# Second convolution and routing of a two-layer conv and mixture-of-experts network: other steps for the links of two norms

**Profile.** How to read it: one execution, slowest core, us unless ns; L and a number is a source line. 1 busy time by engine, 2 the same in 40 slices (tenths; PEclk the granted TensorE clock), 3 DMA queues, 4 the chain that set the end, 5 groups by cost and what they waited for, 6 DMA issues and landing times. The chain is left out here.

```text
span 1364.7 us, 26463 instructions
## 1 busy us (share of the span) xinstructions
PE 1086.2 (80%) x6194; PEld 857.1 (63%) x6194; DVE 930.4 (68%) x3628; ACT 642.2 (47%) x1379; POOL 739.2 (54%) x719
## 2 busy tenths in 40 slices
PE   1499422499999998999389889789879679999982
PEld 0499412388887887989255555455545368888872
DVE  5766344388666675665366767667776588888897
ACT  1456334355555543444434745555654425555441
POOL 0233336567777777654440663663663776666652
PEclk9999855599999998999689989889989779999996
DMA  9243153322222224221610121121110223333498
GB/s 203 84 115 111 31 175 88 81 66 77 75 79 74 76 76 159 84 69 48 188 51 1 48 61 36 38 67 38 29 30 17 63 77 94 92 93 93 115 247 246
DMA packets 100984, 119.24 MB, mean 87 GB/s; under 512 B 29041, under 2 KB 81712, under 8 KB 99950
## 3 DMA queue, kind: packets, MB, share of 16 engines
q1 hardware_dynamic: 68031, 70.36, 20.1%
q0 software_dynamic: 20928, 40.15, 9.9%
q10 hardware_dynamic: 11887, 7.12, 1.9%
HBM read 67.55 MB, written 46.27 MB: 83 GB/s over the span
## 5 line engine op out<-in xcount | busy, mean ns | idle before, releaser
L637 POOL DMA_INDIRECT routed<-r_xn,r_slot x160 | 176.3, 1102 | 201.7 <-DVEq L626 158.7
L1170 POOL DMA_INDIRECT routed<-r_xn,r_slot x160 | 157.9, 987 | 80.4 <-issue 59.2
L1284 POOL DMA_INDIRECT answers<-c_x x152 | 150.8, 992 | 81.0 <-ACT c_x L1277 52.4
L1633 POOL DMA_INDIRECT answers<-c_c x152 | 146.6, 965 | 87.5 <-issue 65.0
L2058 PE MATMUL c_pz<-c_c,down 116*120 116x512 f32 (+1 forms) x392 | 193.3, 609 | 0.0
L1268 PE MATMUL r_ps_xy<-w,c_x 128*128 x1216 | 165.8, 280 | 22.9 <-DVE e_xl L1225 22.3
L1268 PEld LDWEIGHTS r_ps_xy<-w,c_x 128*128 128x128 f32 x1216 | 148.9, 193 | 32.2 <-issue 31.5
L1258 DVE COPY c_x<-r_ps_ht 128x512 f32<-128x512 f32 x152 | 104.3, 686 | 62.9 <-PE r_ps_ht L1250 61.1
L2032 PE MATMUL c_py<-c_xh,gl 121*116 121x512 f32 (+1 forms) x196 | 118.5, 604 | 30.1 <-DVE c_xl L2171 22.3
L1277 ACT ACTIVATE c_x<-r_ps_xy,c_x 128x128 f32<-128x128 f32 x152 | 55.7, 367 | 147.1 <-PE r_ps_xy L1268 145.4
L2181 DVE SCALAR_TENSOR_TENSOR c_c<-c_a 116x1024 f32<-116x1024 f32 (+1 forms) x60 | 76.9, 1281 | 67.6 <-ACT c_a L2119 66.5
(11 more groups left out here) (274 smaller groups left out, 2836.5 us busy)
## 6 DMA issues: line engine op xcount, KB each, us to landing
answers<-answers SPq DMA_DIRECT2D x23, 480.0 KB, 4.4
c_c<-routed SPq DMA_DIRECT2D x159, 66.0 KB
c_w<-in_w SPq DMA_DIRECT2D x26, 393.8 KB, 3.7
c_x<-routed SPq DMA_DIRECT2D x152, 66.0 KB
routed<-r_xn,r_slot POOLq DMA_INDIRECT x320, 2.4
c_x<-in_xh SPq DMA_DIRECT2D x4, 1170.0 KB, 8.5
w1l<-in_w SPq DMA_DIRECT2D x2, 2048.0 KB, 10.3
out<-x ACTq DMA_DIRECT2D x16, 240.0 KB
```

The costliest lines, as they stand in the source:

```text
L637: ro.nc.gpsimd.indirect_dma_start(ro.xs, bass.IndirectOffsetOnAxis(ap=ro.slot[0:px, q, c:c + 1], axis=0), ro.xn[0:px, q, k, t, :], None).t ...
L1170: ro.nc.gpsimd.indirect_dma_start(ro.xs, bass.IndirectOffsetOnAxis(ap=ro.slot[0:px, q, c:c + 1], axis=0), ro.xn[0:px, q, k, t, :], None).t ...
L1284: ex.nc.gpsimd.indirect_dma_start(ex.ys, bass.IndirectOffsetOnAxis(ap=ex.dest[:, slot:slot + 1], axis=0), ex.y[:, slot, :], None).then_inc ...
L1633: ex.nc.gpsimd.indirect_dma_start(ex.ys, bass.IndirectOffsetOnAxis(ap=ex.dest[:, s:s + 1], axis=0), ex.y[:, s, :], None).then_inc(ex.store ...
```

**Old kernel.**

| what | value |
|---|---|
| median of 3 runs | 1369.09 us (1368.41 to 1370.15) |
| the profiled execution's own time | 1366.47 us |
| its span | 1364.7 us |
| mean granted TensorE clock | 0.913 |
| PE busy | 1086.2 us (80%) |
| DVE busy | 930.4 us (68%) |
| POOL busy | 739.2 us (54%) |
| ACT busy | 642.2 us (47%) |

**Computes.**

```
x = x + conv0(ln_c(x))                    # 7 x 7 depthwise
t = tokens(x); t = t + moe0(ln_t(t))      # 8 experts, top 2, silu
x = image(t)
x = x + conv1(ln_c(x))                    # up FIR 2x (58 x 58), bias, leaky 0.2, clip, down FIR
t = tokens(x); t = t + moe1(ln_t(t))      # router logits, top 2 weights, gated experts
```

**Change tried.** Only step numbers, one count and two waits change; the instructions stay. For `lnc` measure and root move one step earlier, scale too, and normalise stays where it was, in a list of its own. For routing root goes from +2 to +3, scale from +3 to +4, normalise from +3 to +5, the copy of the rows from +4 to +6, the turn from +4 to +7, and all behind it three steps later. `AHEAD` goes from 7 to 9. Before each measure DVE now also waits until ACT has applied the previous tile's norm. The parts of the experts' table that DVE makes in turn 3 move by five steps.

```diff
-        AHEAD = 7
+        AHEAD = 9
-        MEASURE, ROOT, SCALE, HIGH, SPLIT = ([ROWS * q - n for q in range(QT)] for n in (8, 6, 5, 4, 3))
+        MEASURE, ROOT, SCALE, NORMALISE, HIGH, SPLIT = ([ROWS * q - n for q in range(QT)] for n in (9, 7, 6, 5, 4, 3))
-        table_at = lambda it, n: n // 3 if isinstance(it, int) and it == ALL - 1 and n % 3 == 2 and n // 3 <= 5 else None
+        table_at = lambda it, n: n // 3 - 2 if isinstance(it, int) and it == ALL - 1 and n % 3 == 1 and 2 <= n // 3 <= 7 else None
...
-                for ig, q in due(it, n, after(7)):
+                for ig, q in due(it, n, after(10)):
                     route_logits(ro, pe, ig, q)
-                for ig, q in due(it, n, after(9)):
+                for ig, q in due(it, n, after(12)):
                     route_ranks(ro, pe, ig, q, tb)
                 for ig, p in pair(it, n - LAG):
                     down(ig, p)
-                for ig, q in due(it, n, after(4)):
+                for ig, q in due(it, n, after(7)):
                     route_turn(ro, pe, ig, q)
...
-                for ig, q in due(it, n, after(2)):
+                for ig, q in due(it, n, after(3)):
                     norm_root(ro.norm, act, ig, q)
-                for ig, q in due(it, n, after(4)):
+                for ig, q in due(it, n, after(6)):
                     route_copy_rows(ro, act, ig, q)
+                for ig, q in due(it, n, after(8)):
+                    route_copy_turned(ro, act, ig, q)
+                for ig, q in due(it, n, NORMALISE):
+                    normalise(ig, q)
                 for ig, q in due(it, n, after(5)):
-                    route_copy_turned(ro, act, ig, q)
-                for ig, q in due(it, n, SCALE):
-                    normalise(ig, q)
-                for ig, q in due(it, n, after(3)):
                     route_normalise_by_act(ro, act, ig, q)
-                for ig, q in due(it, n, after(8)):
+                for ig, q in due(it, n, after(11)):
                     route_exponent(ro, act, ig, q)
...
                 need(dve, an.added, g + 1, lnc.beat)
+                need(dve, lnc.applied, g, lnc.beat)
...
                 need(dve, z_added, g + 1, ro.norm.beat)
+                need(dve, ro.norm.applied, g, ro.norm.beat)
...
-                for ig, q in due(it, n, after(3)):
+                for ig, q in due(it, n, after(4)):
                     norm_scale(ro.norm, dve, ig, q)
...
-                for ig, q in due(it, n, after(7)):
+                for ig, q in due(it, n, after(10)):
                     route_pick(ro, dve, ig, q)
-                for ig, q in due(it, n, after(9)):
+                for ig, q in due(it, n, after(12)):
                     route_place(ro, dve, ig, q)
```

**Outcome.** Faster: a run takes 1.6% less time than it did.

The changed kernel takes 1348.01 us in the median of six runs (1339.88 to 1349.9), the kernel before in the same comparison 1368.45; that is 20.4 us less, a ratio of 0.9839, 95% interval 0.9821 to 0.9856. The profiled execution took 1348.96 us with a span of 1347.2, against 1366.47 and 1364.7: 17.5 us less, of the 27.1 that were forecast.

What follows compares the result with a forecast made beforehand. PE's waits for ACT's normalise at turn starts were taken as the bound, with DVE next. Windows -28.4, start -1.9, end +3.2 sum to -27.1 us: 1342.0; own range 1331 to 1353, 8-in-10 range 1327 to 1363.

Steps and rivals of the forecast that it cites:

- The windows, -28.4: Three windows holding the first dozen steps of turns 1 to 3: 142.0 us would become 113.6, DVE's load plus ranks' wait.
- The turn's wait: PE's turn of the normalised rows waits 31.4 us for ACT's normalise; expected to fall under 5 us.
- the 3.8 us for the ranks: PE's wait for ranks in the windows, expected to stay at 3.8 us since picks and ranks keep their two steps.
- rival 1: DVE and ACT stay in step; half of DVE's wait for ACT's copy stays: -6.8 us, 1362; chance 0.16.
- PE is one step behind an engine that is none behind another: Routing: PE turns in s+4, ACT normalises and DVE scales both in s+3, so any DVE delay reaches PE.
- The adds, -4.1: Third window loses its two adds, each costing DVE 2.07 us beside the leaky pair: 4.1 us off DVE.
- The start, -1.9: First turn: ACT's wait for a shift goes (-5.9), measure before split +1.9, two more adds +2.1.
- The end, +3.2: Stage end: POOL's five tiles of scatters end 5.0 us later, less 1.8 us of slack before DVE's split.
- The two new waits, 0: Each DVE measure waits until ACT has applied the previous tile's norm; costed at nothing.
- Rival 3: The wait moves: PE's 31.4 us at the turn return at the ranks, behind DVE's pick; +1.3 us, 1370; chance 0.06.
- Rival 4: Slower: the new waits put DVE behind ACT at the windows' measures; +13.5 us, 1383; chance 0.06.
- Rival 2: PE becomes the bound in the windows, 97.4 + 3.8 = 101.2 us; -44.8 us in all, 1324; chance 0.12.

Runs made afterwards that it cites:

- c_ranks_13: clear_first with TensorE's ranks and VectorE's placing one step later, 13 steps behind the last downward product instead of 12: 1335.85 us.
- c_unrolled: clear_first with turns 1 and 2 written out instead of looped, except on GpSimd and the DMA queue: 1336.81 us.
- c_adds_quiet: clear_first with ten groups of answers ahead and GpSimd's five adds of a turn moved behind the third tile's scatter: 1338.89 us.
- routing_only: The changed kernel with the convolution norm's steps as before, scale and normalise in one step; the rest stays changed: 1366.53 us.
- ahead_only: The kernel before with nine groups of answers ahead instead of seven, nothing else: 1367.49 us.
- clear_first: The changed kernel with GpSimd's two memsets of the routing's buffers ahead of the first nine adds instead of behind them: 1341.26 us.
- lnc_only: The changed kernel with the routing's steps and the tables' place as before; convolution norm's new steps and nine groups ahead stay: 1369.84 us.

**Why the prediction was right, and where it was not.**

The forecast, 1342, missed the measured 1348 by 6 us, and the range held it. The sum of 27.1 us came out as 17.5 in the profiled executions: windows and start are 6.3 and 5.3 us worse than forecast, the end 1.0. The 3.0 us in the quiet steps, which stood in no term, made up for part of it, and that is luck.

**The windows, -28.4.** Right in kind, too large: -22.1. The turn's wait fell to nothing, as said, and DVE's own load was read rightly: 101.3 us by the forecast, 99.2 measured. What failed is the 3.8 us for the ranks: the sign "PE waiting long at the ranks" appeared, with 11.1 us, the split took 3.2, and behind both came the half clock. It did not stay near 1.00 but was 0.91, 0.88 and 0.95; and not DVE is the busiest engine there but PE, with 103.7 us against 99.2. The 113.6 us came from summing DVE's load as if PE had to stand still whenever DVE was behind. That load was no floor: with other places for the same work the stretches went down to 98.1 (the quiet steps of turns 1 and 2, at 53 us, as long as before). Three things had a part in the 118.6: how many steps PE may run ahead of a late pick (one more bought 4.8 us in c_ranks_13), the loop's way back (7.7 in c_unrolled) and the adds (5.5 in c_adds_quiet).

Two readings behind that sum were also off, since the earlier trace rows reach over the quiet steps of turns 1 and 2. In the three windows alone PE's wait at the turn is 29.7 us and not 31.4, DVE's wait for copies 18.6 and not 33.2, and DVE's gaps sum to 3.5 and not 5.6. The forecast would have been 2.1 us lower by it, and the bound of rival 1 took half of a wait of which nearly half lies elsewhere. And the bounds of the parts as stated add up to 1328.5 and 1362, so the 1331 to 1353 that was given as their range is narrower than they are.

**Which chain.** The step that failed is "PE is one step behind an engine that is none behind another", read for the routing's chain alone. routing_only removes that link and the turn's wait, and gains 2 us. The convolution norm had the same fault, scale and normalise in one step, and the change mends both. The trace of before had a sign of it, in ACT's waits from 755 to 1003 us:

```profile
ACT c_xf L457 <- DVE lnc_shift L448: 17.7, 11, 3.2
```

But PE's own waits hardly name that chain (0.9 us for the split), so what it holds up was not to be seen in them.

**The adds, -4.1.** Mis-sized for the third window: ahead_only shows -1.1 where DVE has other waits. Where those waits are gone, in turn 1, c_adds_quiet shows 4.5 for two adds.

**The start, -1.9.** Wrong in sign: +3.4 in all. The measure ahead of the split cost 0.8, not 1.9: from ACT's upper part of the first tile (L2114) to the first copy it is 4.1 us, before 3.3. The term that failed is the count of two more adds at 2.1: what they push back, the memset, is an instruction of POOL too, and clear_first puts its price at 6.7 us of the median. With it moved, first step and first stretch together come out within 0.3 us of before's, and ACT still waits 2.6 us there for the shift, so not all of the 5.9 was to be had either.

**The end, +3.2.** Right in kind: +4.2. The scatters end 4.1 us later and not 5.0, and the slack of 1.8 wasn't there: the first answer's scatter follows the last tile's in POOL's row, and the end keeps its 255.5 us to it.

**The two new waits, 0.** 1.3 us, in two places: small, but one of the signs that the prediction had named for being wrong.

**The rivals.** Rival 3 came true by a quarter (the ranks' wait grew by 7.3 us, the turn's fell by 31.4). Rival 4 did not. Rival 1 describes each half of the change by itself. Rival 2, PE as the bound, is where the later kernels arrive: 98.1 us against its 101.2.

**What to carry to other kernels.**

When two engines hand work to each other in several chains, look for every link whose two halves stand in one step: taking one out can gain nothing while the next one holds, as here, so judge such edits together. When more work is put ahead of a rare long instruction, follow that instruction too, and see what it lands beside. And when an engine seems full in a stretch, first ask whether those who read its results have a step more to wait: its work may fit in later.

**What the runs showed of the hardware.**

A memset of 128 x 5280 numbers on POOL (4.51 us) stretched a VectorE clip from 0.69 to 6.04 us, and in ahead_only an instruction of 0.17 us (L427) to 4.22. Both are TENSOR_SCALAR rows. The leaky unit, a SCALAR_TENSOR_TENSOR, ran at its usual 1.23 us beside the same memset before the change and at 1.22 in lnc_only, while beside an add it took 2.44. So the delay hangs on which VectorE instruction meets which POOL instruction.

The clip's row begins 0.94 us before the memset's, but while the add ahead of it still ran (695.75 to 697.70), and it ends 0.59 us after the memset (702.14): by these rows it lost to two POOL instructions in a row. The Trainium skill, SBUF — State Buffer, section "SBUF: two separate sides", has whichever starts first, a GpSimd operation or a VectorE one in a mode that uses both ports, hold the shared port pair for a whole instruction while the other fully blocks. The rows agree, if the clip ran in such a mode and if a VectorE row's start is not yet the start of its access; neither is shown here. The prediction weighed this rule against two adds of 1.2 us an instruction and found 0.4 us in it; what it left out was the 4.5 us instruction behind them.

Small VectorE instructions are caught as well: a 120 x 4 product (L622) of 0.17 us took 1.80 beside an add at 792.5. The way back of the hardware loop over turns cost VectorE 2.9 us before the change and 3.7 behind it.
